# Two flat steps of the pair-interaction kernel issued among the gathers, summed by VectorE alone

## The chip, the cores and the metric

The kernel runs on all 8 cores of one Trainium2 chip. Each core takes 256 of the 2048 rows of the batch as two tiles of 128 rows (tile 0 and tile 1), with the same program and no exchange between cores. The metric is the device time in microseconds (us) of the slowest core.

## The reference, cut to what matters

```
e = stack([tbl_f[ids[:, f]] for f in range(32)], axis=1)      # (2048, 32, 64), gathered rows
xi, xj = e[:, idx_i, :], e[:, idx_j, :]                       # all 496 pairs i < j
left = einsum('bpd,pde->bpe', xi, W)                          # one 64x64 matrix per pair
z = sum(left * xj, axis=-1)                                   # (2048, 496)
h = concatenate([z, dense_ctx], axis=1)                       # (2048, 512)
h = maximum(h @ W_top1 + b_top1, 0)                           # 512
h = maximum(h @ W_top2 + b_top2, 0)                           # 256
y = h @ W_top3                                                # (2048, 1)
```

Everything is float32.

## The kernel before, in words

Two neighbouring fields 2m and 2m+1 are a "twin" m (16 twins per tile). GpSimd gathers the rows of one field of one tile by one indirect DMA, 64 in all, in the order of ARRIVALS: tile 0 from twin 15 down to twin 0, then tile 1 likewise (L260). TensorE transposes each twin as it lands (L384) into one of four slots of x_ps, and ScalarE copies it out into x (L281). SyncE loads the weights w in 15 pieces of two cells, in the order of W_CELLS, and after them the weights of the three top layers.

The 496 pairs are cut into cells: 24 "row" cells (one twin against four others), 4 "square" cells, 2 "next" cells and one "own" cell. 16 row cells are worked on "tall", with the pairs' elements along the partitions, and the other 15 cells "flat", with the batch rows along the partitions. Every flat cell is one step for each tile, every tall cell is two steps for both tiles together, so there are 30 flat and 32 tall steps. `step_list` places the flat steps at every second position from 0 to 58; the tall ones fill the rest.

A step on TensorE (L409 flat, L422 tall, L402 the own cell) writes 1024 columns into one of three slots of `left`. VectorE multiplies them with the right-hand fields into a flat or tall buffer (L343, L351) and signals prod_ready. For a flat step ScalarE then sums 9 of the 16 pairs (L288), GpSimd adds the halves and quarters of the other 7 (L271, L274), and VectorE, three steps later, reduces those to seven numbers of z (`end_sums`, L358). For tall steps TensorE sums two at a time against a 0/1 matrix (L435). TensorE transposes a finished chunk of flat z (L449) in the middle and at the end of the steps. Then the three top layers follow (L454, L496, L500, L502).

The order on each engine is written out by hand. TensorE takes all 32 transposes, waits until all copies are made, and only then takes step 0:

```
for i, (t, m) in enumerate(ARRIVALS):
    pe.wait_ge(rows_loaded[i], 32)
    ...
pe.wait_ge(x_ready, len(ARRIVALS))
...
    if k < CAREFUL and k:
        pe.wait_ge(prod_ready, k)
    elif k >= NLEFT:
        pe.wait_ge(prod_ready, slot_free(k))
```

CAREFUL is 2, so step 1 waits for the product of step 0. There are four flat buffers (NFLATS); a flat product waits until ScalarE and VectorE have summed the one that used its buffer before.

Of the kernel before, what the change touches and what calls it, by code (L numbers as in the profile page):

```python
# [15 lines left out]
F, D = 32, 64  # L16
# [42 lines left out]
    return [(2 * m + h, j) for h in range(2) for m, a, n in pieces(s) for j in range(2 * a, 2 * (a + n))]  # L59

N_TALL = 16
CHUNK_CELLS = P // 16
TALL_CELLS = ROW_CELLS[:N_TALL]
FLAT_CELLS = ROW_CELLS[N_TALL:] + OTHER_CELLS + [("own",)]
W_CELLS = FLAT_CELLS[:-1] + TALL_CELLS  # L70
NTALL, NFLAT = 2 * N_TALL, TB * len(FLAT_CELLS)
TALL_CHUNKS = N_TALL // CHUNK_CELLS
# [1 line left out]
NSTEP = NTALL + NFLAT  # L74


def step_list():
    flat = [("flat", c, t) for c in range(len(FLAT_CELLS)) for t in range(TB)]
    tall = [("tall", n) for n in range(NTALL)]
    places = [n * (NSTEP - 4) // (NFLAT - 1) for n in range(NFLAT)]  # L80
    return [flat.pop(0) if k in places else tall.pop(0) for k in range(NSTEP)]


STEPS = step_list()
# [3 lines left out]
def flat_before(k):  # L88
    return sum(s[0] == "flat" for s in STEPS[:k])
# [12 lines left out]
NLEFT = 3  # L102
NFLATS, NTALLS = 4, 6

ACT_PAIRS = 9

TURN = 2
# [11 lines left out]
    return k - NLEFT + 1 if k < NSTEP - 1 else NSTEP - 2  # L119


ARRIVALS = [(t, m) for t in range(TB) for m in range(NM - 1, -1, -1)]


W_PIECES = [2] * 15
W_BEGIN = [sum(W_PIECES[:c]) for c in range(len(W_PIECES) + 1)]
# [6 lines left out]


SUMS_AT = {AT["tall", NTALL // TALL_CHUNKS * (c + 1) - 1] + NLEFT: c for c in range(TALL_CHUNKS - 1)}
Z_FLAT_AT = {AT["flat", CHUNK_CELLS * (c + 1) - 1, TB - 1] + 4: c for c in range(FLAT_CHUNKS - 1)}


def build():
# [14 lines left out]
    with ExitStack() as ctx:  # L154
# [94 lines left out]
        @block.gpsimd  # L249
        def _(pool):  # L250
            nc.gpsimd.memset(ident[:, :], 0.0).then_inc(ident_zeroed, 1)
            pool.wait_ge(ident_zeroed, 1)
            nc.gpsimd.affine_select(out=ident[:, :], in_=ident[:, :], compare_op=ALU.not_equal, fill=1.0,
                                    base=0, pattern=[[-1, P]], channel_multiplier=1).then_inc(ident_ready, 1)
            nc.gpsimd.memset(picks[:, :], 0.0).then_inc(ident_zeroed, 1)
            pool.wait_ge(ident_zeroed, 2)
            nc.gpsimd.memset(picks[0:D, 30:31], 1.0)
            nc.gpsimd.memset(picks[D:P, 31:32], 1.0).then_inc(picks_ready, 1)
            pool.wait_ge(ids_loaded, 16)
            for i, (t, m) in enumerate(ARRIVALS):  # L260
                for f in (2 * m, 2 * m + 1):
                    pool.indirect_dma_start(  # L262
                        rows[:, t, f, :], None, tables[f],
                        bass.IndirectOffsetOnAxis(ap=ids[:, t, f:f + 1], axis=0),
                    ).then_inc(rows_loaded[i], 16)
            for k in range(NSTEP):
                if STEPS[k][0] == "flat":
                    n = flat_before(k)
                    pool.wait_ge(prod_ready, k + 1)
                    pairs = flat_products(k).rearrange("p (r d) -> p r d", d=D)[:, ACT_PAIRS:, :]  # L270
                    nc.gpsimd.tensor_tensor(pairs[:, :, 0:D // 2], pairs[:, :, 0:D // 2], pairs[:, :, D // 2:D],  # L271
                                            ALU.add).then_inc(halved, 1)
                    pool.wait_ge(halved, n + 1)
                    nc.gpsimd.tensor_tensor(pairs[:, :, 0:D // 4], pairs[:, :, 0:D // 4], pairs[:, :, D // 4:D // 2],  # L274
                                            ALU.add).then_inc(quartered, 1)

        @block.scalar
        def _(act):
            for i, (t, m) in enumerate(ARRIVALS):
                act.wait_ge(x_in_psum, i + 1)  # L280
                nc.scalar.activation(x[:, m, t, :], x_ps[:, i % K1, :], ACT.Copy).then_inc(x_ready, 1)  # L281

            def add_up(k):
                t, c, at = z_place(k)
                act.wait_ge(prod_ready, k + 1)
                for r in range(ACT_PAIRS):
                    pair = flat_products(k)[:, r * D:(r + 1) * D]
                    last = nc.scalar.activation(pair, pair, ACT.Copy, accum_out=z[:, t, c, at + r:at + r + 1])  # L288
                last.then_inc(summed_by_act, 1)

            for k in range(NSTEP):
                if STEPS[k][0] == "flat":
# [12 lines left out]
            nc.scalar.activation(zT[:, TALL_CHUNKS - 1, :, :], sum_ps[:, :, :], ACT.Copy).then_inc(sums_ready, 1)  # L305
            act.wait_ge(top_loaded, 16 * N_TOP)
            act.wait_ge(h1_in_psum, 1)
            for q in range(K1 // 2):
                nc.scalar.activation(h1T[:, q, :], h1_ps[:, q, :], ACT.Relu, bias=b1[:, q:q + 1]).then_inc(h1_by_act, 1)
            act.wait_ge(h2_in_psum, 1)  # L310
            nc.scalar.activation(h2T[:, 0, :], h2_ps[:, 0, :], ACT.Relu, bias=b2[:, 0:1]).then_inc(h2_by_act, 1)  # L311
            act.wait_ge(y_in_psum, 1)
            nc.scalar.activation(y_sb[:, :], y_ps, ACT.Copy).then_inc(y_ready, 1)  # L313

        @block.vector
        def _(dve):
            def multiply_flat(k):
# [1 line left out]
                s = FLAT_CELLS[c]  # L319
                n = flat_before(k)  # L320
                if n >= NFLATS:
                    dve.wait_ge(summed_by_act, n - NFLATS + 1)
# [30 lines left out]

            def end_sums(k):
                t, c, at = z_place(k)
                dve.wait_ge(quartered, flat_before(k) + 1)
                pairs = flat_products(k).rearrange("p (r d) -> p r d", d=D)[:, ACT_PAIRS:, 0:D // 4]
                nc.vector.tensor_reduce(z[:, t, c, at + ACT_PAIRS:at + 16], pairs, AXIS.X, ALU.add).then_inc(summed_by_dve, 1)  # L358

            for k in range(NSTEP):  # L360
                dve.wait_ge(left_done, k + 1)
                if STEPS[k][0] == "flat":
                    multiply_flat(k)
                else:
                    multiply_tall(k)
                if k >= 3 and STEPS[k - 3][0] == "flat":
                    end_sums(k - 3)
            dve.wait_ge(top_loaded, 16 * N_TOP)
            dve.wait_ge(h1_in_psum, 2)
# [6 lines left out]
        def _(pe):  # L376
            pe.wait_ge(ident_ready, 1)
            w_seen = set()
            for i, (t, m) in enumerate(ARRIVALS):
                pe.wait_ge(rows_loaded[i], 32)  # L380
                if i:
                    pe.wait_ge(x_ready, i)
                pair = rows[:, t, 2 * m:2 * m + 2, :].rearrange("p f d -> p (f d)")
                nc.tensor.transpose(x_ps[:, i % K1, :], pair, ident[:, :]).then_inc(x_in_psum, 1)  # L384
            pe.wait_ge(x_ready, len(ARRIVALS))
            pe.wait_ge(picks_ready, 1)

            def wait_for_w(i):
                c = w_piece(i)
# [48 lines left out]
                last.then_inc(tall_summed, 1)  # L438

            def turn_z(c):  # L440
                steps = TB * min(CHUNK_CELLS * (c + 1), len(FLAT_CELLS))
                pe.wait_ge(summed_by_act, steps)
# [15 lines left out]

            given = 0
            for k in range(NSTEP):  # L460
                if k < CAREFUL and k:
                    pe.wait_ge(prod_ready, k)
                elif k >= NLEFT:
                    pe.wait_ge(prod_ready, slot_free(k))
                if STEPS[k][0] == "flat":
                    left_flat(k)
                else:
                    left_tall(k)
                if k in Z_FLAT_AT:
# [82 lines left out]
```

## Time and profile before

| | us |
|---|---|
| median of 3 runs | 193.81 |
| lowest and highest run | 193.56, 194.7 |
| the profiled execution | 193.25 |
| its span on the slowest core (core 1) | 191.7 |
| its span on core 5, the quickest | 183.1 |
| TensorE busy on core 1 | 109.9 |
| VectorE busy on core 1 | 77.8 |
| ScalarE busy on core 1 | 80.7 |
| GpSimd busy on core 1 | 94.0 |

The profile is one execution. A span is the time from a core's first instruction to its last; the execution's own time is a little longer than the longest span. Busy times are sums over the whole span, and TensorE's are modelled, since matmuls overlap.

### The profile page before, as it was taken

The page shows a single profiled execution, that of the slowest core. Times are in us where ns is not written, and L with a number is a line of the kernel's source. Part 1 is how long each engine was busy: PE and PEld are TensorE (multiplying, and loading weights), DVE is VectorE, ACT ScalarE, POOL GpSimd, SP SyncE. Part 2 cuts the span into 40 slices and gives each one's busy share as a digit, 9 for nine tenths or more (in the row PEclk, how much of TensorE's full clock was granted, in tenths as well). Part 3 has the DMA queues.
Part 4 walks back from the last instruction along what each step waited for, and adds up shares of the span by engine and source line. Part 5 has one row for each costly group of instructions (what it writes and reads, how often), then busy time and mean ns, then how long its engine had stood idle before and what let it go on. Part 6 is the DMA issues. An engine that isn't in the chain of part 4 may idle for free.

```text
span 191.7 us, 3079 instructions; the slowest of 8 cores (183.1 to 191.7 us)
## 1 busy us (share of the span) xinstructions
PE 109.9 (57%) x856; PEld 67.7 (35%) x856; DVE 77.8 (41%) x95; ACT 80.7 (42%) x581; POOL 94.0 (49%) x133
## 2 busy tenths in 40 slices
PE   0001111231111111151759999999889999998995
PEld 0000000110000000011434554555666677886682
DVE  0000000000000000002087899999969999988011
ACT  0021111121111111102237789999987999974111
POOL 4777777777777777701022344444434444431000
PEclk9999999999999999999966999999999999999999
DMA  5999999811111111100000000000000000000000
GB/s 86 289 309 299 320 342 294 287 25 25 27 27 27 27 29 27 27 7 0 0 3 0 0 2 5 0 0 5 0 0 5 2 0 3 7 0 0 3 0 0
DMA packets 5506, 12.04 MB, mean 63 GB/s; under 512 B 2161, under 2 KB 2162, under 8 KB 5362
## 3 DMA queue, kind: packets, MB, share of 16 engines
q1 hardware_dynamic: 3442, 9.76, 15.9%
q0 software_dynamic: 2048, 2.10, 5.0%
q8 instruction: 7, 0.11, 0.2%
q14 instruction: 9, 0.07, 0.1%
HBM read 11.85 MB, written 0.00 MB: 62 GB/s over the span
## 4 chain that ended last, share of the span: by engine, by line
another core or an unknown queue 49%; PE 34%; issue 7%; DVE 7%; DVEq 0%; ACT 0%; ACTq 0%
PE left L422 11%; PE left L409 9%; PE sum_ps L435 6%; PE left L454 4%; DVE tall L351 3%; DVE flat L343 3%; PE left L402 2%; PE left L496 2%; DVE z L358 1%; PE x_ps L449 0%; PE left L500 0%; ACT h2T L311 0%; PE left L502 0%; ACT y_sb L313 0%
## 5 line engine op out<-in xcount | busy, mean ns | idle before, releaser
L288 ACT ACTIVATE flat<-flat 128x64 f32<-128x64 f32 x270 | 65.0, 242 | 22.6 <-DVE flat L343 22.6
L343 DVE TENSOR_TENSOR flat<-left,rows 128x1024 f32<-128x1024 f32 x30 | 36.5, 1215 | 89.4 <-remote 88.7
L262 POOL DMA_INDIRECT rows<-tbl,ids_sb x64 | 60.5, 946 | 18.5 <-issue 17.0
L384 PE MATMUL x_ps<-ident,rows 128*128 128x128 f32 x32 | 14.3, 447 | 69.0 <-DMA rows<-tbl,ids_sb 54.1
L288 ACT ACTIVATION_READ_ACCUMULATOR flat<-flat 128x1 f32 x270 | 50.5, 187 | 0.0
L271 POOL TENSOR_TENSOR flat<-flat 128x224 f32<-128x224 f32 x30 | 19.8, 660 | 55.2 <-DVE flat L343 55.2
L351 DVE TENSOR_TENSOR tall<-left,x 128x1024 f32<-128x1024 f32 x32 | 38.9, 1216 | 11.1 <-remote 6.8
L422 PE MATMUL left<-x,w 64*128 64x256 f32 x256 | 36.7, 407 | 4.7 <-DVE flat L343 4.0
L409 PE MATMUL left<-w,x 64*128 64x512 f32 (+2 forms) x192 | 34.0, 464 | 4.3 <-DVE tall L351 3.5
L281 ACT ACTIVATE x<-x_ps 128x128 f32<-128x128 f32 x32 | 8.9, 277 | 60.6 <-PE x_ps L384 38.0
L384 PEld LDWEIGHTS x_ps<-ident,rows 128*128 128x128 f32 x32 | 5.8, 182 | 77.2 <-issue 77.2
L422 PEld LDWEIGHTS left<-x,w 64*128 64x128 f32 x256 | 24.7, 196 | 19.2 <-issue 17.8
L409 PEld LDWEIGHTS left<-w,x 64*128 64x128 f32 x192 | 17.1, 198 | 9.2 <-issue 8.1
L435 PE MATMUL sum_ps<-tall,picks 128*32 128x256 f32 x256 | 17.1, 388 | 0.0
L274 POOL TENSOR_TENSOR flat<-flat 128x112 f32<-128x112 f32 x30 | 12.6, 421 | 4.6 <-POOL flat L271 0.5
L435 PEld LDWEIGHTS sum_ps<-tall,picks 128*32 128x32 f32 x256 | 6.8, 110 | 10.8 <-issue 7.6
L358 DVE TENSOR_REDUCE z<-flat 128x7 f32<-128x112 f32 x30 | 7.7, 258 | 0.0
L454 PE MATMUL left<-zT,w_sb 128*128 128x256 f32 x32 | 7.4, 386 | 0.0
L281 ACT ACT_TABLE_LOAD x1 | 1.3, 1283 | 13.0 <-issue 13.0
L454 PEld LDWEIGHTS left<-zT,w_sb 128*128 128x128 f32 x32 | 5.9, 190 | 1.5 <-issue 0.7
L371 DVE TENSOR_SCALAR h1T<-left,b_sb 128x256 f32<-128x256 f32 x2 | 0.9, 478 | 7.9 <-PE left L454 7.9
L402 PEld LDWEIGHTS left<-w_own_sb,x 64*128 64x128 f32 x64 | 3.9, 188 | 0.1
(26 smaller groups left out, 18.1 us busy)
## 6 DMA issues: line engine op xcount, KB each, us to landing
w<-w_cross SPq DMA_DIRECT2D x15, 512.0 KB, 5.7
rows<-tbl,ids_sb POOLq DMA_INDIRECT x64
w_sb<-w SPq DMA_DIRECT2D x1, 1024.0 KB
w_sb<-w SPq DMA_DIRECT2D x1, 512.0 KB
w_own_sb<-w_own SPq DMA_DIRECT2D x1, 256.0 KB
ids_sb<-ids SPq DMA_DIRECT2D x1, 32.0 KB, 1.7
z<-dense SPq DMA_DIRECT2D x1, 16.0 KB
w_sb<-w SPq DMA_DIRECT2D x1, 1.0 KB
```

The source lines that it names most:

```text
L262: pool.indirect_dma_start(rows[:, t, f, :], None, tables[f], bass.IndirectOffsetOnAxis(ap=ids[:, t, f:f + 1], axis=0),).then_inc(rows_load ...
L271: nc.gpsimd.tensor_tensor(pairs[:, :, 0:D // 2], pairs[:, :, 0:D // 2], pairs[:, :, D // 2:D], ALU.add).then_inc(halved, 1)
L274: nc.gpsimd.tensor_tensor(pairs[:, :, 0:D // 4], pairs[:, :, 0:D // 4], pairs[:, :, D // 4:D // 2], ALU.add).then_inc(quartered, 1)
L281: nc.scalar.activation(x[:, m, t, :], x_ps[:, i % K1, :], ACT.Copy).then_inc(x_ready, 1)
L288: last = nc.scalar.activation(pair, pair, ACT.Copy, accum_out=z[:, t, c, at + r:at + r + 1])
L343: nc.vector.tensor_tensor(out, factors, right, ALU.mult).then_inc(prod_ready, 1)
L351: nc.vector.tensor_tensor(tall[:, n % NTALLS, :].rearrange("p (h c) -> p h c", h=2), left[:, slot(k), :, :], right.unsqueeze(1).broadcast_ ...
L384: nc.tensor.transpose(x_ps[:, i % K1, :], pair, ident[:, :]).then_inc(x_in_psum, 1)
L409: last = nc.tensor.matmul(at[:, h, col:col + 2 * n * D], x[halves(h), m, t, :], w[halves(h), c, col:col + 2 * n * D], start=True, stop=True)
L422: last = nc.tensor.matmul(left[:, slot(k), h, u * ROWS:(u + 1) * ROWS], w[halves(h), i, col:col + P], x[halves(h), m, :, :].rearrange("p t ...
L435: last = nc.tensor.matmul(sum_ps[32 * g:32 * (g + 1), :, :].rearrange("p t n -> p (t n)"), picks[:, 30 - 2 * s:62 - 2 * s], tall[:, i % NT ...
L454: got = nc.tensor.matmul(h1_ps[:, q, :], w1[:, c, q * P:(q + 1) * P], zT[:, c, :, :].rearrange("p t n -> p (t n)"), start=first and q % 2 ...
```

## The change

Two flat steps of tile 0, those of the flat cells 0 and 1, become steps 0 and 1 and are given to TensorE among the transposes: step 0 behind the 8th twin's transpose and step 1 behind the 10th. For that the cells are divided in another way: the flat row cells are now those of high twins (11 to 6), the tall ones those of low twins (5 to 0), and the flat cells are sorted so that those which need only high twins come first. The products of the two early steps are reduced by VectorE alone, all 16 pairs in one instruction directly behind the product; ScalarE and GpSimd skip them, and the counts that others wait for are shifted by two. The other 28 flat steps are spread between the 32 tall ones from step 2 on, and step 2 waits for all copies as step 0 did. The early wait of step 1 for the product of step 0 stays, and steps 2 and 3 have the same wait.

```
-TALL_CELLS = ROW_CELLS[:N_TALL]
-FLAT_CELLS = ROW_CELLS[N_TALL:] + OTHER_CELLS + [("own",)]
+NEARLY = 2
+EARLY_AT = (8, 10)
+TALL_CELLS = ROW_CELLS[-N_TALL:]
+FLAT_CELLS = sorted(ROW_CELLS[:-N_TALL] + OTHER_CELLS, key=first_twin, reverse=True) + [("own",)]
...
+def arrived(c, t):
+    return 1 + ARRIVALS.index((t, first_twin(FLAT_CELLS[c])))
+EARLY = [("flat", c, 0) for c in range(NEARLY)]
...
-    places = [n * (NSTEP - 4) // (NFLAT - 1) for n in range(NFLAT)]
-    return [flat.pop(0) if k in places else tall.pop(0) for k in range(NSTEP)]
+    places = [NEARLY + n * (NSTEP - NEARLY - 4) // (len(flat) - 1) for n in range(len(flat))]
+    return EARLY + [flat.pop(0) if k in places else tall.pop(0) for k in range(NEARLY, NSTEP)]
...
                 # GpSimd and ScalarE
-                if STEPS[k][0] == "flat":
+                if STEPS[k][0] == "flat" and k >= NEARLY:
...
                 # VectorE
             def end_sums(k):
+                pairs = flat_products(k).rearrange("p (r d) -> p r d", d=D)
+                if k < NEARLY:
+                    dve.wait_ge(prod_ready, k + 1)
+                    nc.vector.tensor_reduce(z[:, t, c, at:at + 16], pairs, AXIS.X, ALU.add).then_inc(summed_by_dve, 1)
+                else:
+                    dve.wait_ge(quartered, flat_before(k) - NEARLY + 1)
...
+                if k < NEARLY:
+                    end_sums(k)
-                if k >= 3 and STEPS[k - 3][0] == "flat":
+                if k >= NEARLY + 3 and STEPS[k - 3][0] == "flat":
                     end_sums(k - 3)
...
                 # TensorE
-                if k < CAREFUL and k:
+                if k < NEARLY:
+                    turn_x(EARLY_AT[k - 1] if k else 0, EARLY_AT[k])
+                    pe.wait_ge(x_ready, arrived(*STEPS[k][1:]))
+                if k == NEARLY:
+                    turn_x(EARLY_AT[-1], len(ARRIVALS))
+                    pe.wait_ge(x_ready, len(ARRIVALS))
+                if 0 < k < NEARLY + CAREFUL:
                     pe.wait_ge(prod_ready, k)
```

`turn_x(first, last)` is the loop of the transposes of before over a part of ARRIVALS.

## Rows read from the trace of the kernel before

**Rows 1.** Spans of the cores: us from first to last instruction, granted clock.

```profile
core 1: 191.7 us, clock 0.982
...
core 3: 190.3 us, clock 1.000
core 4: 185.5 us, clock 1.000
...
core 6: 186.1 us, clock 1.000
```

**Rows 2.** Core 1, stretches: busy us of PE, PEld, DVE, ACT, POOL; granted clock; DMA.

```profile
70.00:80.00 10.00, 1.79 (x4) 0.73 (x4) 0.00 (x0) 1.11 (x4) 7.82 (x9) 1.00 0.12 27
...
120.00:130.00 10.00, 10.00 (x86) 5.39 (x84) 10.00 (x13) 9.29 (x76) 4.35 (x8) 1.00 0.00 1
...
150.00:160.00 10.00, 10.00 (x124) 7.31 (x116) 10.00 (x13) 9.29 (x76) 4.59 (x9) 1.00 0.01 2
```

**Rows 3.** Core 1, line 262, the gather issues: duration ns min/median/max, first and last start.

```profile
L262 POOL DMA_INDIRECT rows<-tbl,ids_sb x64: 940/944/1097, 3.6 to 80.2; - x64
```

**Rows 4.** Core 1, TensorE in order of time: transposes 8 to 11, 14 and 32.

```profile
28.98 0.45 PE L384 MATMUL x_ps<-ident,rows 128*128 128x128 f32 x1 [1.44 <-issue]
31.00 0.45 PE L384 MATMUL x_ps<-ident,rows 128*128 128x128 f32 x1 [1.58 <-DMA rows<-tbl,ids_sb]
34.67 0.45 PE L384 MATMUL x_ps<-ident,rows 128*128 128x128 f32 x1 [3.22 <-DMA rows<-tbl,ids_sb]
36.71 0.45 PE L384 MATMUL x_ps<-ident,rows 128*128 128x128 f32 x1 [1.60 <-issue]
...
40.54 0.45 PE L384 MATMUL x_ps<-ident,rows 128*128 128x128 f32 x1 [0.52 <-issue]
...
82.89 0.45 PE L384 MATMUL x_ps<-ident,rows 128*128 128x128 f32 x1 [1.97 <-DMA rows<-tbl,ids_sb]
```

**Rows 5.** Core 1, TensorE and VectorE in order of time, first two steps.

```profile
84.06 2.08 PE L409 MATMUL left<-w,x 64*128 64x512 f32 x4 [0.73 <-ACT x L281]
88.67 1.23 DVE L343 TENSOR_TENSOR flat<-left,rows 128x1024 f32<-128x1024 f32 x1 [88.67 <-remote]
...
90.14 2.08 PE L422 MATMUL left<-x,w 64*128 64x256 f32 x8 [4.01 <-DVE flat L343]
...
96.74 1.23 DVE L351 TENSOR_TENSOR tall<-left,x 128x1024 f32<-128x1024 f32 x1 [6.85 <-remote]
```

**Rows 6.** Core 1, VectorE in order of time, in the middle of the steps.

```profile
145.91 1.21 DVE L343 TENSOR_TENSOR flat<-left,rows 128x1024 f32<-128x1024 f32 x1
147.04 1.21 DVE L351 TENSOR_TENSOR tall<-left,x 128x1024 f32<-128x1024 f32 x1
148.18 0.25 DVE L358 TENSOR_REDUCE z<-flat 128x7 f32<-128x112 f32 x1
148.35 1.21 DVE L343 TENSOR_TENSOR flat<-left,rows 128x1024 f32<-128x1024 f32 x1
```

**Rows 7.** Core 4, chain that ended last, TensorE's pieces after the start.

```profile
93.72 0.86 PE left L422 x8
...
97.46 1.00 PE sum_ps L435 x16
```

**Rows 8.** Core 1, TensorE in order of time, z transposition of the first flat chunk.

```profile
139.50 0.41 PE L449 MATMUL x_ps<-ident,z 128*128 128x128 f32 x2 [1.48 <-DVE z L358]
```

**Rows 9.** Core 1, tile w: time from issue to landing of its loads.

```profile
DMA to landing us min/median/max: 5.1/5.7/6.3
```

**Rows 10.** Core 4, TensorE and VectorE in order of time, step 0.

```profile
86.27 2.08 PE L409 MATMUL left<-w,x 64*128 64x512 f32 x4 [0.73 <-ACT x L281]
88.46 1.22 DVE L343 TENSOR_TENSOR flat<-left,rows 128x1024 f32<-128x1024 f32 x1 [88.46 <-PE left L409]
```

**Rows 11.** Core 1, line 271, GpSimd's larger addition: duration ns min/median/max, first and last start.

```profile
L271 POOL TENSOR_TENSOR flat<-flat x30: 651/661/674, 90.0 to 172.3; 128x224 f32<-128x224 f32 x30
```

More of the change, by code:

```diff
@@ L59, in cell_pairs, with first_twin @@
     return [(2 * m + h, j) for h in range(2) for m, a, n in pieces(s) for j in range(2 * a, 2 * (a + n))]
+def first_twin(s):
+    return 0 if s[0] == "own" else min(m for m, a, n in pieces(s))
 N_TALL = 16
+NEARLY = 2
+EARLY_AT = (8, 10)
 CHUNK_CELLS = P // 16
-TALL_CELLS = ROW_CELLS[:N_TALL]
-FLAT_CELLS = ROW_CELLS[N_TALL:] + OTHER_CELLS + [("own",)]
+TALL_CELLS = ROW_CELLS[-N_TALL:]
+FLAT_CELLS = sorted(ROW_CELLS[:-N_TALL] + OTHER_CELLS, key=first_twin, reverse=True) + [("own",)]
 W_CELLS = FLAT_CELLS[:-1] + TALL_CELLS
@@ L74 @@
 NSTEP = NTALL + NFLAT
+ARRIVALS = [(t, m) for t in range(TB) for m in range(NM - 1, -1, -1)]
+def arrived(c, t):
+    return 1 + ARRIVALS.index((t, first_twin(FLAT_CELLS[c])))
+EARLY = [("flat", c, 0) for c in range(NEARLY)]
+assert all(arrived(c, t) < at <= len(ARRIVALS) for (_, c, t), at in zip(EARLY, EARLY_AT))
 def step_list():
-    flat = [("flat", c, t) for c in range(len(FLAT_CELLS)) for t in range(TB)]
+    flat = [s for s in (("flat", c, t) for c in range(len(FLAT_CELLS)) for t in range(TB)) if s not in EARLY]
     tall = [("tall", n) for n in range(NTALL)]
-    places = [n * (NSTEP - 4) // (NFLAT - 1) for n in range(NFLAT)]
-    return [flat.pop(0) if k in places else tall.pop(0) for k in range(NSTEP)]
+    places = [NEARLY + n * (NSTEP - NEARLY - 4) // (len(flat) - 1) for n in range(len(flat))]
+    return EARLY + [flat.pop(0) if k in places else tall.pop(0) for k in range(NEARLY, NSTEP)]
 STEPS = step_list()
@@ L119, in slot_free @@
     return k - NLEFT + 1 if k < NSTEP - 1 else NSTEP - 2
-ARRIVALS = [(t, m) for t in range(TB) for m in range(NM - 1, -1, -1)]
 W_PIECES = [2] * 15
@@ L135 @@
 SUMS_AT = {AT["tall", NTALL // TALL_CHUNKS * (c + 1) - 1] + NLEFT: c for c in range(TALL_CHUNKS - 1)}
-Z_FLAT_AT = {AT["flat", CHUNK_CELLS * (c + 1) - 1, TB - 1] + 4: c for c in range(FLAT_CHUNKS - 1)}
+LAST_FLAT = [max(AT["flat", i, t] for i in range(CHUNK_CELLS * c, min(CHUNK_CELLS * (c + 1), len(FLAT_CELLS)))
+                 for t in range(TB)) for c in range(FLAT_CHUNKS)]
+Z_FLAT_AT = {LAST_FLAT[c] + 4: c for c in range(FLAT_CHUNKS - 1)}
 def build():
@@ L266, in _ @@
             for k in range(NSTEP):
-                if STEPS[k][0] == "flat":
-                    n = flat_before(k)
+                if STEPS[k][0] == "flat" and k >= NEARLY:
+                    n = flat_before(k) - NEARLY
                     pool.wait_ge(prod_ready, k + 1)
@@ L291, in _ @@
             for k in range(NSTEP):
-                if STEPS[k][0] == "flat":
+                if STEPS[k][0] == "flat" and k >= NEARLY:
                     add_up(k)
@@ L321, in multiply_flat @@
                 if n >= NFLATS:
-                    dve.wait_ge(summed_by_act, n - NFLATS + 1)
+                    if n >= NFLATS + NEARLY:
+                        dve.wait_ge(summed_by_act, n - NFLATS - NEARLY + 1)
                     dve.wait_ge(summed_by_dve, n - NFLATS + 1)
@@ L355, in end_sums @@
                 t, c, at = z_place(k)
-                dve.wait_ge(quartered, flat_before(k) + 1)
-                pairs = flat_products(k).rearrange("p (r d) -> p r d", d=D)[:, ACT_PAIRS:, 0:D // 4]
-                nc.vector.tensor_reduce(z[:, t, c, at + ACT_PAIRS:at + 16], pairs, AXIS.X, ALU.add).then_inc(summed_by_dve, 1)
+                pairs = flat_products(k).rearrange("p (r d) -> p r d", d=D)
[4 more added lines that the diff above has]
+                    dve.wait_ge(quartered, flat_before(k) - NEARLY + 1)
+                    nc.vector.tensor_reduce(z[:, t, c, at + ACT_PAIRS:at + 16], pairs[:, ACT_PAIRS:, 0:D // 4],
+                                            AXIS.X, ALU.add).then_inc(summed_by_dve, 1)
             for k in range(NSTEP):
@@ L378, in _, with turn_x @@
             w_seen = set()
[L379 to L385, printed above, removed]
-            pe.wait_ge(picks_ready, 1)
+            pe.wait_ge(picks_ready, 1)
+            def turn_x(first, last):
+                for i in range(first, last):
+                    t, m = ARRIVALS[i]
+                    pe.wait_ge(rows_loaded[i], 32)
+                    if i:
+                        pe.wait_ge(x_ready, i)
+                    pair = rows[:, t, 2 * m:2 * m + 2, :].rearrange("p f d -> p (f d)")
+                    nc.tensor.transpose(x_ps[:, i % K1, :], pair, ident[:, :]).then_inc(x_in_psum, 1)
             def wait_for_w(i):
@@ L440, in turn_z @@
             def turn_z(c):
-                steps = TB * min(CHUNK_CELLS * (c + 1), len(FLAT_CELLS))
-                pe.wait_ge(summed_by_act, steps)
+                steps = flat_before(LAST_FLAT[c]) + 1
+                pe.wait_ge(summed_by_act, steps - NEARLY)
                 pe.wait_ge(summed_by_dve, steps)
```

## The prediction, made before the changed kernel ran

> **What bounds the kernel now.** I read the span of each core first, then the busy time in stretches, then the single instructions where one stretch turns into the next. The time belongs to core 1, whose span is 191.7 us while core 4 needs 185.5 us [rows 1]. The profiled execution took 193.25 us, which is 1.55 us beyond that span and 0.56 us below the median of 193.81 us.
>
> The span falls into two halves. Up to about 84 us TensorE has little to do: from 70 to 80 us it is busy 1.79 us of 10 while GpSimd is busy 7.82 us [rows 2]. GpSimd issues its 64 gathers one after another, the last at 80.2 us, about 0.94 us each [rows 3], and the transposes keep step with them: the last one starts at 82.89 us, 1.97 us after TensorE ran dry [rows 4]. VectorE does nothing in this half; its first product starts at 88.67 us [rows 5]. Then come the 62 steps, and there VectorE is the limit: it is busy 10.00 of 10 us from 120 to 130 and from 150 to 160 us [rows 2]. TensorE reads 10.00 there too, but its ends are modelled. The starts on VectorE decide it: flat product at 145.91, tall product at 147.04, reduction at 148.18, next flat product at 148.35 us [rows 6]. So a tall product occupies VectorE for 1.13 us, a flat product with its small reduction for 1.13 + 0.17 = 1.30 us, and two flat and two tall steps for 4.88 us. TensorE where nothing holds it needs 0.86 us for a step and 1.00 us for the sum behind two tall steps [rows 7], so 4 x 0.86 + 1.00 = 4.44 us for the same four steps. ScalarE is busy 9.29 of 10 us [rows 2], close behind.
>
> **What leaves the second half.** Two of the 30 flat steps. In a stretch that VectorE paces each is worth 1.30 us: 2 x 1.30 = **2.60 us**. If TensorE paced it, each would be worth 0.86 us, together 1.72 us. These are the two ends; I take 2.60, as the starts in rows 6 are VectorE's own spacing. The spots where something else paces are the start (below), the z transposition in the middle, where TensorE stands 1.48 us until a reduction is done [rows 8], and the last talls. None of them is removed and none gets longer: the flat steps now stand at 2, 4, ..., 28, 31, 33, ..., 55, 58, the transposition of the first flat chunk moves from step 34 to step 32 but still comes four steps behind the last flat step of its chunk, and the last three steps are talls as before. At two places two talls now follow each other (29 and 30, 56 and 57). That is 2 x 1.13 us on VectorE and 2 x 0.86 us on TensorE, so VectorE stays the slower; I cost it at nothing. GpSimd and ScalarE lose two flat steps each, which takes load from engines that are not the limit.
>
> **What enters the first half.** TensorE gets two steps. Steps at the start of the second half, after the same idle engine, took 2.08 us where later ones take 0.86 [rows 5, 7], so I charge 2.08 us each. The first stands behind the 8th transpose, which starts at 28.98 us. It would end near 29.43 + 2.08 = 31.5 us, and the 9th transpose, which started at 31.00 us, slips by about half a microsecond. The second stands behind the 10th (34.67 us) and ends near 37.2 us, half a microsecond behind the start of the 11th (36.71 us). A transpose whose rows are there follows the one before after 0.52 us and takes 0.45 us (the 14th), about 1 us together, where 1.97 us of waiting stand before the last one [rows 4]. So the slip is gone within a few twins, more than 40 us ahead of the last one. No gather waits for TensorE, and the ScalarE copies wait only for the transposes. The weights of both steps are the first of SyncE's loads after the ids, and the landings that the trace shows took 5.1 to 6.3 us [rows 9]. Even if that piece came ten microseconds after the 8th transpose, the slip would be repaid at about 1 us a twin. Cost: nothing; without that cover it would be 2 x 2.08 us.
>
> VectorE gets two products (1.21 us each) and two reductions of all 16 pairs. No such reduction is in the trace. The 7-pair one over 112 elements takes 0.25 us and a product over 1024 elements 1.21 us [rows 6]; the line through these two puts 1024 elements at about 1.2 us, scaling the small one up gives 0.25 x 1024 / 112 = 2.3 us. VectorE's next work comes 45 us later, so either costs nothing. The new wait of the reduction for its own product has nothing queued behind it but step 1 and, much later, step 2. The first two flat buffers are freed by VectorE alone, long before flat steps 4 and 5 ask for them. ScalarE and GpSimd have no early step, so the copies and the gathers are not queued behind anything new.
>
> **The start of the second half is copied, not shortened.** Today step 0 runs as soon as the last copy is there and step 1 waits for its product; afterwards step 2 and step 3 do the same.
>
> **Sum:** 193.25 - 2.60 = 190.65 us against the profiled execution, and 193.81 - 2.60 = **191.2 us** on the scale of the median. About 1%, here 1.94 us, is what a measurement of this kernel tells from no change, so the bounds are 191.87 and 195.75 us.
>
> **The rivals.** (1) *The late first products go as well.* On core 1 TensorE's step 0 ends at 84.06 + 2.08 = 86.14 us, yet VectorE starts on it at 88.67 us; step 1 ends at 92.22, VectorE starts at 96.74 us, and its mean granted clock is 0.982 where the others have 1.000 [rows 1, 5]. Core 4 is not late: 86.27 + 2.08 = 88.35, start at 88.46 us [rows 10]. The other long core, 3, I take to be late too. The trace names no releaser inside the core. If this belongs to the first use of something on VectorE, the early products take it into idle time. Without the late flat product core 1 would be at 191.7 - 2.6 - 2.4 = 186.7 us, and core 3 at no more than 190.3 - 2.6 = 187.7, so the time would be 188.8 to 189.8 us on the median's scale (1.55 + 0.56 us more). If both late products went, core 6 would be last: 186.1 - 2.6 + 1.55 + 0.56 = 185.6 us. Against it: the second late product is the first tall one, which the change leaves where it is, and core 4 meets its first flat product without any delay.
>
> (2) *TensorE paces after all*: 1.72 us instead of 2.60 gives 192.1 us, within 1%. For it: TensorE also reads 10.00 of 10 busy. Against it: 4.44 us against 4.88 us of four steps.
>
> (3) *VectorE's early work holds GpSimd while it prepares gathers.* This is the way to a slower kernel. The gathers follow each other without a pause and the second half cannot start before the last, so a hold counts in full. The early work is 2 x (1.2 + 1.2) = 4.8 us; if GpSimd stood all that time the result is 193.81 + 4.8 - 2.6 = 196.0 us (198.2 with the long reductions). It turns into a loss from 1.3 us held per early step. Against it: GpSimd's own additions on the same memory take 0.651 to 0.674 us, all 30, from the first at 90.0 us, when VectorE rests between 88.67 + 1.23 and 96.74 us, to those in the stretches where VectorE is full [rows 2, 5, 11]. But no row shows a gather issue beside VectorE work, which is what keeps this rival alive.
>
> A page of the Trainium skill bears on this rival from both sides. In "SBUF — State Buffer", section "SBUF: two separate sides", it warns that a VectorE instruction in a two-port mode keeps GpSimd from writing descriptors, so that the DMA looks blocked; by that alone the sum would be the 196.0 us above. Its section "Who interferes with whom" then takes both early operations out: a tensor_reduce never contends on this chip, and a tensor_tensor does so only with two inputs in SBUF, while the early product reads one of its two from PSUM; by that the sum stays at 191.2 us. The additions above agree; for gather issues no run here shows it yet.
>
> (4) *The early steps do not come early*, for instance held by their weights. Then the two steps run in front of the others with the same cost as now: 193.8 us.
>
> **How the numbers follow.** Forecast 0.55 (190.4 to 192.1, the scatter of the runs around 191.2), rival 1 0.18, rival 2 0.15, rival 3 0.07, rival 4 0.05. Faster by over 1%: most of the forecast, 0.47, and rival 1, so 0.65. Within 1%: 0.08 + 0.15 + 0.05 = 0.28. Slower: 0.07. The range from 188.0 to 193.4 holds the forecast, rival 2 and the likelier half of rival 1, and leaves out rival 3, rival 4 and the far end of rival 1.
>
> **What would show it.** In the changed trace: two flat products with reductions on VectorE near 32 and 38 us; gather issues still about 0.94 us each, the last at about 80.2 us; the last transpose still near 83 us on core 1; 28 flat and 32 tall products behind it at 1.13 us from start to start; from the first step of the second half to the end 2.6 us less on each core. Products that start late on cores 1 and 3 again would speak against rival 1. I am wrong if gather issues beside the early work grow, or if the second half shrinks by clearly less than 2.6 us on cores without late products.

## The result, and the profile after

The changed kernel is slower: 200.45 us in the median of 4 runs against 194.25 us for the kernel before on the same chip, ratio 1.0313 (95% interval 1.0255 to 1.0371). I had forecast 191.2 us. Each median holds one run of the slower state, 203.33 us (the profiled execution, though all its clocks read 1.000) and 200.05 us, and the ratio leaves both out. The other runs of the changed kernel took 199.62 to 200.87 us and show the same pattern on the same cores.

The spans of the cores (us from first to last instruction, granted clock) split by die, cores 0 to 3 and cores 4 to 7:

```profile
core 0: 196.2 us, clock 1.000
core 1: 199.2 us, clock 1.000
core 2: 199.4 us, clock 1.000
core 3: 201.8 us, clock 1.000
core 4: 182.3 us, clock 1.000
core 5: 180.6 us, clock 1.000
core 6: 183.2 us, clock 1.000
core 7: 181.0 us, clock 1.000
```

Cores 4 and 6 had 185.5 and 186.1 us [rows 1], cores 5 and 7 had 183.1 and 183.5. So die 1 gained 2.5 to 3.2 us, about the 2.60 us of the prediction, and die 0 (186.3, 191.7, 186.9 and 190.3 us before) lost 7.5 to 12.5 us, in the other runs 5.9 to 9.5. The metric is the slowest core, so only the loss counts.

Core 4 does what the prediction wrote down. Its instructions in order of time (start, duration, engine, line, what) around the second early step:

```profile
35.35 2.08 PE L439 MATMUL left<-w,x 64*128 64x512 f32 x4
...
37.55 1.23 DVE L364 TENSOR_TENSOR flat<-left,rows 128x1024 f32<-128x1024 f32 x1 [3.10 <-PE left L439]
...
38.35 0.45 PE L416 MATMUL x_ps<-ident,rows 128*128 128x128 f32 x1 [0.52 <-ACT x L301]
...
38.88 1.22 DVE L380 TENSOR_REDUCE z<-flat 128x16 f32<-128x1024 f32 x1
...
38.90 0.28 ACT L301 ACTIVATE x<-x_ps 128x128 f32<-128x128 f32 x1 [0.69 <-PE x_ps L416]
...
86.22 2.08 PE L439 MATMUL left<-w,x 64*128 64x256 f32 x8 [0.62 <-ACT x L301]
...
88.41 1.23 DVE L364 TENSOR_TENSOR flat<-left,rows 128x1024 f32<-128x1024 f32 x1 [48.31 <-PE left L439]
```

VectorE takes the product 2.20 us behind the step's first matmul, a copy follows its transpose by 0.55 us, and the second half starts at 86.22 us, where it was 86.27 [rows 10]. Now the same on core 0:

```profile
36.04 2.08 PE L439 MATMUL left<-w,x 64*128 64x512 f32 x4
...
38.05 0.47 PE L416 MATMUL x_ps<-ident,rows 128*128 128x128 f32 x1
...
46.77 1.22 DVE L364 TENSOR_TENSOR flat<-left,rows 128x1024 f32<-128x1024 f32 x1 [11.80 <-remote]
...
50.25 0.28 ACT L301 ACTIVATE x<-x_ps 128x128 f32<-128x128 f32 x1 [13.01 <-issue]
...
84.28 0.44 PE L416 MATMUL x_ps<-ident,rows 128*128 128x128 f32 x1 [2.36 <-issue]
...
86.66 0.28 ACT L301 ACTIVATE x<-x_ps 128x128 f32<-128x128 f32 x1 [2.52 <-remote]
...
97.93 0.45 PE L416 MATMUL x_ps<-ident,rows 128*128 128x128 f32 x1 [0.52 <-ACT x L301]
...
98.48 0.28 ACT L301 ACTIVATE x<-x_ps 128x128 f32<-128x128 f32 x1 [0.69 <-PE x_ps L416]
...
99.01 2.08 PE L439 MATMUL left<-w,x 64*128 64x256 f32 x8 [0.62 <-ACT x L301]
```

Read the distance from a TensorE start to the start of what consumes its result, since TensorE's ends are modelled. The second early product comes 10.73 us behind its first matmul, not 2.20. From the 12th on a transpose needs 2.38 us to its copy (mostly 2.49 on cores 1 and 3) instead of 0.55, and since TensorE waits for each copy, one twin takes 2.80 us where the gathers bring one every 2.4 or 2.5. So the slip is not repaid while the gathers run; the distance is back at 0.54 from 94 us on (core 0, 97.93 to 98.48 in the rows) or from 101 us on (core 3). Step 2 then starts at 99.01 us on core 0 and at 105.68 on core 3, where step 0 started at 84.49. Behind that point core 3 is *shorter* than it was: 201.8 - 105.68 = 96.1 us against 190.3 - 84.49 = 105.8, 9.7 us less: more than the two steps that left, and its first products there are no longer late.

The gather issues did not change (core 0, line 282: duration ns min/median/max, first and last start; compare [rows 3]):

```profile
L282 POOL DMA_INDIRECT rows<-tbl,ids_sb x64: 941/947/1100, 3.8 to 82.7; - x64
```

The granted clock reads 1.000 (the 2.4 GHz level) on all eight cores, so that column does not show what is late.

### The profile page after: what moved, and what is told of

It reads as the page before. It is cut to its first block, busy times and chain, and to the rows that moved or that the text cites. A ratio compares the mean times of both kernels' runs of the same rounds, so it can differ in the third digit from the quotient of the medians.

```text
span 201.8 us, 3034 instructions; the slowest of 8 cores (180.6 to 201.8 us)
## 1 busy us (share of the span) xinstructions
PE 108.9 (54%) x856; PEld 67.3 (33%) x856; DVE 79.9 (40%) x95; ACT 76.3 (38%) x545; POOL 91.9 (46%) x129
## 4 chain that ended last, share of the span: by engine, by line
PE 31%; issue 27%; another core or an unknown queue 18%; DVE 8%; ACT 5%; POOL 5%; DMA 4%; DVEq 0%; ACTq 0%; POOLq 0%
PE left L452 9%; PE left L439 6%; PE sum_ps L465 5%; POOL rows L282 4%; DVE flat L364 4%; PE x_ps L416 4%; ACT x L301 4%; PE left L484 4%; DMA rows<-tbl,ids_sb 3%; DVE tall L372 3%; PE left L432 2%; PE left L532 2%; DVE z L383 2%; ACT flat L308 1%
## 5 line engine op out<-in xcount | busy, mean ns | idle before, releaser
L308 ACT ACTIVATE flat<-flat 128x64 f32<-128x64 f32 x252 | 60.7, 242 | 16.1 <-DVE flat L364 16.0
L291 POOL TENSOR_TENSOR flat<-flat 128x224 f32<-128x224 f32 x28 | 18.5, 661 | 68.4 <-DVE flat L364 68.4
L308 ACT ACTIVATION_READ_ACCUMULATOR flat<-flat 128x1 f32 x252 | 47.1, 187 | 0.0
L452 PE MATMUL left<-x,w 64*128 64x256 f32 x256 | 35.5, 399 | 1.6 <-DVE flat L364 1.6
L439 PE MATMUL left<-w,x 64*128 64x256 f32 (+2 forms) x192 | 33.8, 465 | 0.7 <-ACT x L301 0.6
L452 PEld LDWEIGHTS left<-x,w 64*128 64x128 f32 x256 | 23.9, 191 | 14.5 <-issue 13.0
L294 POOL TENSOR_TENSOR flat<-flat 128x112 f32<-128x112 f32 x28 | 11.8, 423 | 4.3 <-POOL flat L291 0.5
L383 DVE TENSOR_REDUCE z<-flat 128x7 f32<-128x112 f32 x28 | 7.2, 258 | 0.0
```

Source lines behind the costliest of these rows:

```text
L439: last = nc.tensor.matmul(at[:, h, col:col + 2 * n * D], x[halves(h), m, t, :], w[halves(h), c, col:col + 2 * n * D], start=True, stop=True)
L452: last = nc.tensor.matmul(left[:, slot(k), h, u * ROWS:(u + 1) * ROWS], w[halves(h), i, col:col + P], x[halves(h), m, :, :].rearrange("p t ...
```

## The experiments

Run times are set against the kernel before on the same chip (193.24 to 193.73 us). "Distance" is that from a TensorE start to its consumer: 2.2 us for a first step, 0.54 for a transpose where all is well. The late die was die 0 on some chips and die 1 on others; in any one run it was one die.

### Which engine: e1 and e2

e1 adds the matmuls alone to the kernel before, e2 VectorE's work alone.

```
 # e1, behind a transpose (the trace records each of these matmuls as two)
+if i == 7:  # 4 matmuls 64x128 by 64x256 into left slot 0, not read
+if i == 9:  # 2 matmuls 64x128 by 64x512 into left slot 1, not read
 # e2, on VectorE, after 8 and after 10 copies
+nc.vector.tensor_tensor(flat[:, 3, :], left[:, 2, :, :], right, ALU.mult)
+nc.vector.tensor_reduce(spare, flat[:, 3, :] as 16 pairs, AXIS.X, ALU.add)
```

> The kernel before, with the matmuls of two early steps added behind the 8th and the 10th transpose (8 and 4 matmuls, the same shapes); nobody reads what they write, and VectorE, ScalarE and GpSimd do nothing new. Theory P (the two short bursts of matmuls, on all cores at once, make TensorE's results come several times later on one die, for as long as it then has little to do): the transposes of that die follow each other in about 2.8 us instead of 2.4 until some 90 us, and the time is about that of the changed kernel plus the two steps that are not saved, 200.5 + 2.6 = 203 us (200 to 205). Rival V (VectorE's early products and reductions are what delays): no change against before, 193.5 to 195 us.

> The kernel before, with two products and two 16-pair reductions added on VectorE once 8 and 10 transposes have been copied out (one product input in PSUM, zeros; results are not used); TensorE does nothing new. Theory P: no change against before, 193.5 to 195 us, and transposes at 2.4 us on every core. Rival V: die 0 falls behind as in the changed kernel, 200 us or more.

e1: 203.38 us, ratio 1.0504 (1.0464 to 1.0544), die 0 at 197.6 to 201.6 us and die 1 at 183.4 to 185.7; on core 1 the 11th transpose has a distance of 12.68 us, later ones 2.49. e2: 192.91 us, ratio 0.9982 (0.9954 to 1.0009), the distances as before (core 1's first two products 4.53 and 6.66 us behind their steps, 4.61 and 6.60 in the kernel before). The matmuls are what does it; VectorE's work costs nothing, and having used VectorE early does not cure the late first products either (core 1 still 191.2 us), which ends the reading behind my rival 1.

### How much and when: e3 and e4

```
-NEARLY = 2
-EARLY_AT = (8, 10)
+NEARLY = 1              # e3        # e4: NEARLY = 2
+EARLY_AT = (8,)         # e3        # e4: EARLY_AT = (30, 31)
```

> The change with one early step (behind the 8th transpose) instead of two. Theory P, if it takes the second burst as the traces suggest (results of step 0 came in time, those of step 1 late): the slow stretch does not come or starts later, and the time is near 193.8 - 1.3 = 192.5 us. If one burst is enough: 200 us or more, as with two. Rival V: about half the loss, 196 to 198 us.

> The change with both early steps moved behind the 30th and the 31st transpose, some 2 to 5 us ahead of the end of the gathers. Theory P: no long stretch with little work follows the bursts, so only the late start known from before is left, and the two steps are saved: 193.8 - 2.6 = 191.2 us (189 to 193). Rival V: the same two products and reductions beside the last gathers, so a delay of the last transposes, 194 us or more.

e3: 197.44 us, ratio 1.0205 (1.0160 to 1.0251); one step is enough, and the distances rise from about 31 us on. e4: 197.77 us, 1.0206 (1.0166 to 1.0247), where I expected 191.2. That miss taught more than the hit: on core 1 the early step starts at 78.99 us and its product at 94.43, the 31st transpose has a distance of 15.61 us, and all is normal again by 98 us. So neither pair of positions that I tried is safe.

### A place on the clock, or the gathers: e5 and e6

Both hold the gathers back by 12 large GpSimd fills, about 41 us; e5 is the kernel before, e6 the changed one.

```
+for i in range(12):
+    nc.gpsimd.memset(flat[:, :, :], 0.0)      # ahead of the first gather
```

> The kernel before with 12 large fills on GpSimd ahead of the first gather, so that all gathers, and the steps behind them, come about 41 us later (the loads of w start as before). In the four kernels so far the late results of TensorE on die 0 ended at about the same time on each core (93 to 98 us), whether the first burst came at 30, 79 or 84 us. Theory L (they can occur only up to some 95 us after the launch, whatever the kernel does): steps start at about 125 us without any late product, die 0 is level with die 1, and the time is 186.1 + 1.6 + 41 = 229 us. Rival O (they begin with the first burst of matmuls and last some time from there): late products as before, 193.3 + 41 = 234 us. Rival G (they end with the gathers, some 12 us behind the last one): 234 us too.

> The changed kernel with the same 12 fills; its early steps come at about 71 and 77 us, the last gather at about 121 us. Theory L: transposes of die 0 are slow until about 95 us, then catch up well before the last one, and no step behind them is late: 229 - 2.6 = 226 us. Rival O (about 60 us from the first burst): slow until about 130 us, the last transposes late by some 10 us, 237 to 241 us. Rival G: slow until about 135 us, 241 us.

e5: 236.12 us. The late first products moved along: on core 5 the second step starts at 130.82 us and its product at 139.69. So they are not tied to the time since launch. e6: 241.68 us; the late stretch lasts from about 75 us until 134 (core 4) and 140 (core 5), with the last gathers issued at 125.6 and 123.3 us. Its end moved by some 42 us with the gathers. That is also 60 us after its start, and shortly after the other die began its steps, so e9 to e13 had to part these.

### What kind of TensorE work: e7, e8, e11, e16

```
 # e7: each early step in four pieces, one behind each of the transposes 8 to 11 and 12 to 15
 # e8: e1 with both operands zero
 # e11 and e16: extra transposes into left, not read
+if i in (7, 9):         # e11       # e16: if i < 30
+    for u in range(4):
+        nc.tensor.transpose(left[...], a twin, ident[:, :])
```

> The change with each early step given in four pieces of one 64x128 by 64x256 matmul, one behind each of the transposes 8 to 11 (step 0) and 12 to 15 (step 1), so that no piece is longer than a transpose and the two halves of the array never run together. If it takes a burst of about 2 us to start the late results: no late transposes, two steps saved, 193.3 - 2.6 = 190.7 us (189 to 192). If any matmul beside the transposes starts them: 198 us or more.

> The kernel of the first experiment (the matmuls of two early steps added to the kernel before, nobody reads them), but with operands that are all zero. If the late results follow from the current or power that the bursts draw: zeros draw less, no late transposes, 193.3 us as before. If they follow from the number or timing of matmuls: 203 us as with real data.

> The kernel before with four more transposes of a 128 by 128 tile behind the 8th and behind the 10th, where the changed kernel has its two steps; their results are not read. If only matmuls (not transposes) open the slow stretch: as the kernel before, 193 to 194 us, transposes 0.54 us ahead of their copies on every core. If any bunch of TensorE work does: about 203 us, with the transposes of one die 2.4 us ahead of their copies from about 37 us on.

> The kernel before with four more transposes (about 1.06 us in the rows of e11, unread) behind each of the first 30, so that TensorE is busy about half of its time from the first rows on and no bunch stands out. If the step from sparse to dense opens the slow stretch: none here, 188 to 194. If dense work itself does: from the first twins on, each twin's five transposes take five times as long on one die, over 6 us instead of 1.3, and its 32nd transpose comes far behind the last gather: 203 or more.

e7: 204.83 us (ratio 1.0584, 1.0543 to 1.0624), worse than two whole steps. e8: 203.9 us (1.0542, 1.0453 to 1.0630), as with real data. e11: 199.57 us (1.0315, 1.0218 to 1.0411); I thought transposes harmless, and eight more of them, 1.06 us a bunch, open the stretch on die 0 (2.38 us from about 41 us on). e16: 216.96 us (1.1233, 1.1178 to 1.1289); with five transposes a twin one die is late from about 20 us, and on its core 4 a twin's transpose comes 13.58 us ahead of its copy. So it is not the first matmul, not the data, not the step from sparse to dense, but any of the additions tried here to TensorE's one transpose a twin while gathers run.

The other die of e16 is undisturbed (183.5 to 185.7 us), and yet it is mainly there that the granted clock falls (a mean of 0.87 to 0.88, 0.98 to 0.99 on the late die). Stretches of core 0 (quick) and core 5 (late): busy us, then granted clock, DMA share, GB/s:

```profile
60.00:84.00 24.00, 12.14 (x46) 8.53 (x46) 0.00 (x0) 2.78 (x10) 17.96 (x19) 0.50 0.12 26
```

```profile
60.00:84.00 24.00, 2.59 (x10) 1.85 (x10) 0.00 (x0) 0.56 (x2) 16.70 (x18) 1.00 0.11 26
```

The quick core reads 0.50, the 1.2 GHz level, and passes 46 matmuls; the late one reads 1.00 and passes 10.

### What ends it: e9, e10, e12, e13

A "beat" is one transpose and its copy, released by a VectorE reduction; 16 beats behind the 32nd transpose put about 40 us between the gathers and step 0. e9 is e1 with beats, e10 the kernel before with beats. e12 is e9 with half of the gathers, e13 is e12 with GpSimd busy in their place; in these two, tile 1's rows are rows of the weights, so tile 1's output is not the reference's.

```
 # TensorE, behind the 32 transposes (e9, e10, e12, e13)
+for b in range(16):
+    pe.wait_ge(beat, b + 1)
+    nc.tensor.transpose(x_ps[:, b % K1, :], a twin, ident[:, :])
 # e12, e13: SyncE loads tile 1, GpSimd stops gathering after tile 0
+sp.dma_start(rows[:, 1, 2 * m:2 * m + 2, :], w_in[:, m, 0:2 * D])
 # e13 on GpSimd after its last gather
+for i in range(24):
+    nc.gpsimd.memset(scratch[:, :, :], 0.0)
```

> The kernel of run e1 (two early steps' matmuls, unread), and after the 32nd transpose 16 beats: a transpose and its copy, each released by a VectorE reduction of a little over 2 us, so that about 40 us without a step lie between the last transpose and the first step of the second half. Theory G (the late TensorE results of one die last from the first matmuls until some 10 to 15 us after the last gather, whatever TensorE does then): transposes of the slow die reach their copies after about 2.4 us until about 95 us and after 0.54 us from then on, beats at 0.54 us, products of the second half's first steps about 2.4 us behind their first matmul; about 240 us. Theory T (they last until the chip's cores have been in the dense steps for about 10 us): the slow die's beats stay at 2.4 us until the other die's steps have run for 10 us, so until about 135 us or more. Theory O (a stretch of fixed length, about 60 us from the first matmul): until about 95 us, as by G.

> The kernel before with the same 16 beats after the 32nd transpose and no early matmuls: its first matmul of a step comes some 40 us after the last gather instead of 3. Theory G: no late product in any core, all eight within 2 us of each other as the undisturbed die is today, 186 + 40 = about 226 us. Theory T, or a stretch that any first matmuls open for some 13 us: one die's first products come 5 to 8 us late as in the kernel before, about 233 us.

> Run e9's kernel, with tile 1's rows brought by 16 plain transfers of rows of the first layer's weights instead of its gathers (so tile 1 of the output is not the reference's): the gathers end at about 43 us. Theory G: the slow stretch of one die begins behind the early matmuls and ends at about 55 to 60 us. Theory O: it ends at about 95 us all the same. Theory T: it lasts into the steps. Its time is not compared with a kernel.

> Run e12's kernel (tile 1's rows by plain transfers of rows of the weights, so tile 1 of the output is not the reference's), with GpSimd kept busy by 24 fills of 2048 elements from the end of tile 0's gathers at about 43 us until about 85 us. If any work of GpSimd holds the slow stretch open: it lasts until about 95 us on one die, as in e9. If only the gathers do: it is over at about 49 us, as in e12. Its time is not compared with a kernel.

e9, 242.36 us, core 0: its gathers, then TensorE and ScalarE.

```profile
L265 POOL DMA_INDIRECT rows<-tbl,ids_sb x64: 940/944/1099, 4.0 to 82.8; - x64
```

```profile
87.10 0.44 PE L396 MATMUL x_ps<-ident,rows 128*128 128x128 f32 x1 [2.36 <-ACT x L284]
...
89.48 0.28 ACT L284 ACTIVATE x<-x_ps 128x128 f32<-128x128 f32 x1 [2.52 <-remote]
...
94.09 0.45 PE L396 MATMUL x_ps<-ident,rows 128*128 128x128 f32 x1 [1.35 <-ACT x L284]
...
94.63 0.28 ACT L284 ACTIVATE x<-x_ps 128x128 f32<-128x128 f32 x1 [0.69 <-PE x_ps L396]
```

e12, the same core:

```profile
L268 POOL DMA_INDIRECT rows<-tbl,ids_sb x32: 940/944/1097, 3.7 to 42.6; - x32
```

```profile
37.25 0.47 PE L401 MATMUL x_ps<-ident,rows 128*128 128x128 f32 x1
...
47.43 0.28 ACT L289 ACTIVATE x<-x_ps 128x128 f32<-128x128 f32 x1 [11.74 <-remote]
...
49.25 0.45 PE L401 MATMUL x_ps<-ident,rows 128*128 128x128 f32 x1 [0.95 <-ACT x L289]
...
49.79 0.28 ACT L289 ACTIVATE x<-x_ps 128x128 f32<-128x128 f32 x1 [0.69 <-PE x_ps L401]
```

In e9 the distance is normal from 94 us on (97.5 on core 1), while the first step of any core starts at 123.46 us (core 5): not tied to the steps (theory T falls). In e12 it is normal from 49 us on (50.6 on core 1): no fixed length of 60 us (theory O falls). Of what I varied only the gathers' end goes with it: 6 to 9 us behind the core's last issue in e12, 11 to 17 in e9 and up to 20 in the changed kernel (core 3). I had put 10 to 15 (theory G), so the tail is not a fixed time, and what sets its length is open. In e13 GpSimd goes on working and the distance is normal all the same from 50 us on (core 5, whose die was the late one):

```profile
38.52 0.45 PE L408 MATMUL x_ps<-ident,rows 128*128 128x128 f32 x1 [1.18 <-issue]
...
42.59 9.51 POOL L279 MEMSET scratch<- 128x2048 f32 x5
...
49.74 0.28 ACT L296 ACTIVATE x<-x_ps 128x128 f32<-128x128 f32 x1 [11.37 <-remote]
...
50.16 0.45 PE L408 MATMUL x_ps<-ident,rows 128*128 128x128 f32 x1 [11.20 <-ACT x L296]
...
50.70 0.28 ACT L296 ACTIVATE x<-x_ps 128x128 f32<-128x128 f32 x1 [0.69 <-PE x_ps L408]
```

So it is the gathers and not GpSimd being busy with fills; whether their issue or their transfers, no run parts. e10 closes the circle: 227.7 us, all eight cores between 222.9 and 225.8 us, and on all eight the first two products come 2.2 us behind their steps. The late first products of the kernel before are then most likely the same effect, opened by its own first steps, on core 1 3.9 us behind the start of the last issue [rows 3, 5]: they moved with the gathers in e5 and are gone behind a long pause in e10.

### A kernel that beats both: e14, e15, e17, e18

If so, waiting should win the kernel before its own loss back. These are e10 with 2, 4, 1 and half a beat.

```
-BEATS = 16
+BEATS = 2      # e14        # e15: 4        # e17: 1        # e18: 1, over 1024 elements for 2048
```

> The kernel before with 2 of e10's beats, about 5 us, between the last transpose and the first step, so that the first matmul follows the last gather by about 8 us instead of 3. If that is far enough from the gathers: no late products, 186.1 + 1.6 + 5 = about 193, all cores within 3 us of each other, no slower than the kernel before. If not: the late products stay, about 199.

> The same with 4 beats, about 10 us: first matmul about 13 us after the last gather. Far enough: about 198, cores within 3 us of each other. Not far enough: about 204 with one die late.

> The kernel before with one beat, about 3 us, between the last transpose and the first step; the first matmul of the cores that end last follows their last gather by about 6 us. If that is far enough from the gathers: 186.1 + 1.6 + 3 = about 190.7, faster than the kernel before by 1.5%. If the slow stretch still opens: 193 to 197.

> The same with a reduction of half the size, a pause of about 1.8 us. Far enough from the gathers: about 189.5. If the slow stretch still opens: 193 to 196, the kernel before's late products with the pause ahead of them.

e14: 193.35 us, ratio 1.0007 (0.9987 to 1.0028); the pause costs what it wins, and it does not clear the late products: on cores 5 and 7 the first still comes 4.0 us behind its step, 9.6 us after their last issue, and in one of ten runs core 5 needed 195.6 us. e15: 198.04 us, 1.0254 (1.0202 to 1.0306), pure cost; the first product is at most 2.4 us behind. e17: 191.81 us, 0.9897 (0.9870 to 0.9924). e18: **191.41 us, 0.9890 (0.9868 to 0.9913)**, the lowest median here, by nothing but a wait: step 0 of core 4 starts at 88.81 us instead of 86.27 [rows 10], 2.5 us later. In e18 on its late die, core 4 first, then core 5:

```profile
88.81 2.08 PE L428 MATMUL left<-w,x 64*128 64x512 f32 x4 [0.62 <-ACT tall L288]
...
91.00 1.22 DVE L350 TENSOR_TENSOR flat<-left,rows 128x1024 f32<-128x1024 f32 x1 [3.40 <-PE left L428]
```

```profile
86.56 2.08 PE L428 MATMUL left<-w,x 64*128 64x512 f32 x4 [0.62 <-issue]
...
92.15 1.22 DVE L350 TENSOR_TENSOR flat<-left,rows 128x1024 f32<-128x1024 f32 x1 [6.81 <-remote]
```

Core 4 is on time (2.19 us), core 5, which starts 2.25 us earlier, is still late (5.59 us) and sets the time with 190.0 us. Its own last gather was issued at 80.5 us, but that of core 4 at about 82.8 us. That fits a cause shared by the die; it does not prove one.

So the win on the slowest core is not that its first products come in time. Its third product starts at 98.57 us, that of core 1 in the kernel before at 97.88. What differs is the granted clock behind them. First core 1 of the kernel before, then core 5 of e18, each with its third product and a stretch (busy us, granted clock, DMA share, GB/s):

```profile
97.88 1.22 DVE L343 TENSOR_TENSOR flat<-left,rows 128x1024 f32<-128x1024 f32 x1
98.11 1.23 PE L409 MATMUL left<-w,x 64*128 64x512 f32 x2 [3.36 <-DVE tall L351]
...
98.00:104.00 6.00, 5.89 (x24) 2.96 (x28) 5.22 (x7) 4.52 (x36) 2.15 (x4) 0.50 0.01 3
```

```profile
98.57 1.21 DVE L350 TENSOR_TENSOR flat<-left,rows 128x1024 f32<-128x1024 f32 x1
...
98.00:104.00 6.00, 6.00 (x46) 3.21 (x44) 6.00 (x8) 3.94 (x32) 2.18 (x4) 1.00 0.00 0
```

On core 1 the clock falls to 0.50, the 1.2 GHz level, while TensorE stands 3.36 us for the second late product (it averages 0.78 from 96 to 98 us). From its third product to its end core 1 needs 93.8 us, the other seven cores of that execution 91.6 to 91.9, core 5 of e18 91.4. So late products cost core 1 some 6.5 us (the third starts at 91.43 us on the undisturbed core 5) and the low clock about 2 us more, and e18 wins back only the second, less the 0.7 us by which its third product is later. All 11 runs of the kernel before on the chip of e18 show a mean clock of 0.982 to 0.991 on cores 5 and 7, all six of e18 0.999 or 1.000. Why this wait keeps the clock up is open.

## Why the prediction was wrong, step by step

- **What bounds the kernel, and what leaves the second half**: right. Core 4 after keeps VectorE's spacing (flat product, tall product 1.13 us later, reduction, next flat 1.31 us after the tall, as in [rows 6], where the prediction's rounded terms gave 1.30), and the four undisturbed cores are 2.5 to 3.2 us shorter, for 2.60 forecast:

```profile
140.34 0.26 DVE L383 TENSOR_REDUCE z<-flat 128x7 f32<-128x112 f32 x1
140.52 1.21 DVE L364 TENSOR_TENSOR flat<-left,rows 128x1024 f32<-128x1024 f32 x1
141.65 1.21 DVE L372 TENSOR_TENSOR tall<-left,x 128x1024 f32<-128x1024 f32 x1
142.78 0.26 DVE L383 TENSOR_REDUCE z<-flat 128x7 f32<-128x112 f32 x1
142.96 1.21 DVE L364 TENSOR_TENSOR flat<-left,rows 128x1024 f32<-128x1024 f32 x1
```

- **TensorE's early steps, "the slip is gone within a few twins", cost nothing**: this is the step that failed. It holds on one die. On the other the steps open a stretch in which results come four to five times later than they should, until 11 to 20 us after the core's last gather issue: 0.54 becomes 2.38 us, a twin becomes slower than its gathers, and step 2 starts up to 21 us late. The price that I had put at nothing was a loss of 5.9 to 12.5 us on these cores, with the two steps saved already counted in. I took the durations of [rows 4, 5] as TensorE's own, whatever else ran.
- **VectorE's early work**: right. The reduction of 16 pairs takes 1.22 us, the lower of my two values, and e2 shows no cost.
- **"The start of the second half is copied, not shortened"**: right on die 1, wrong on die 0, as a consequence of the step above; there the late first products vanished and gave some of the loss back.
- **Rival 1** had the right rows and the wrong owner. Late products on cores 1 and 3, with no releaser inside the core, were most likely the same effect in its small form, and core 1's mean clock of 0.982 was its fall to 0.50 behind them. I put the late products down to a first use of VectorE, which e2 rules out. The view that would have told more is the distance from step to product on all eight cores, read by die, beside the end of the gathers.
- **Rival 2** and **rival 4** did not happen (see core 4). **Rival 3** named the right direction, with 196.0 us, by a mechanism that did not happen: on core 0 the gather issues beside VectorE's early work (32 to 50 us) took 0.94 to 0.95 us as ever. That agrees with the section "Who interferes with whom" of the Trainium skill's page "SBUF — State Buffer", by which neither early operation contends with GpSimd there.
- The chance of 0.07 for slower was too small because every rival in which TensorE's price could depend on its neighbours was missing.

What the late stretch is inside the chip stays open; no run here parts a TensorE that works more slowly from results that are signalled late. The page "TensorE: Matmul & The Clock Gate" of the Trainium skill, section "Seeing it yourself", knows a limiter that takes a whole die to 13/16 of the clock, and says that all-zero operands don't trip it. That it is a whole die fits; but zeros did trip what is seen here (e8), and by an estimate from that figure 13/16 would make 0.54 us into 0.66 at most, not 2.38. The same section warns that recorded clock events have been seen to be unreliable on this chip. A late core that reads 1.000 would fit that warning, but no run here shows what its clock was.

## What to carry to other kernels

An engine that idles is not free capacity until its *latency* under the neighbours of that moment has been seen: here a 1 us bunch on an idle TensorE beside indirect gathers made everything behind it late, on one die only. Where first results come late with no releaser inside the core, try a short wait: 2.5 us of it made this kernel 1.1% faster. Then look again at what the wait changed: here the late products stayed on the slowest core, and a fall of the clock went. A kernel's time is its worst core, so read every effect of an edit on all cores before it is believed.

## What the runs showed of the hardware that I had not expected

- While indirect gathers run on all cores, a little TensorE work beyond one transpose a twin makes the results of one whole die late: 2.38 to 2.49 us for 0.54, 10.73 for 2.20, 13.58 with five transposes a twin (e16). It ends 6 to 20 us behind the last issue of the core. Which die it is was the same in all runs on one chip and differs between chips.
- Zero operands (203.9 us), transposes for matmuls (199.57) and small pieces (204.83) do not avoid it; in e13 plain GpSimd fills did not sustain it.
- The granted clock does not show it: 1.000 on all late cores of the changed kernel, and 0.50 on a die that loses nothing (e16). In the steps the level does count: on core 1 of the kernel before 0.50 over some 6 us went with about 2 us lost.
- A VectorE reduction of 1024 elements to 16 takes 1.22 us, as long as a product of the same size (1.23 us).
